# A graph layer on one core: split sums behind the sort, gather waits, and sums per mixer turn

### What does this kernel compute?

```python
def _typed_pass(feat, W, bias, src_idx, dst_idx, etypes, norm_per_edge, n):
    proj = jnp.einsum('ni,rio->rno', feat, W)
    m = proj[etypes, src_idx] + bias
    m = m * norm_per_edge[:, None]
    return segment_sum(m, dst_idx, num_segments=n)
...
m_forward = _typed_pass(feat, Wf, forward_bias, src, dst, etypes, norm_f, n)
m_backward = _typed_pass(feat, Wb, backward_bias, dst, src, etypes, norm_b, n)
...
xn = _layernorm(x, axis=-1)
x = x + gnn(xn, ...) + mix(xn[None], ...)[0]
x = x + ffn(_layernorm(x, axis=-1)[None], ...)[0]
```

### What was edited?

Forward sums from WIDE (the first sum behind the sort) to 399 are all split, not only the odd ones. Gathers 16 to 31 of each direction wait for the one before them on their semaphore, and in the second direction for the sum that frees their buffer, where they waited for one of the first sums of their own direction. The first eight mixer turns take eight sums each, and the other 17 turns share what is left.

```diff
             if GS <= j < RING:
-                G.wait(s_sm, d * TE + j - GS + 1)
-            elif m >= RING:
-                G.wait(s_sm, last_step(m - RING) + 1)
+                e.wait_ge(s_ga[m % GS], 16 * (m // GS))
+            if m >= RING:
+                e.wait_ge(s_sm, last_step(m - RING) + 1)
...
-            if n % 4 == 1 and n + 3 < 2 * TE:
+            if n % 4 == 1 and n + 3 < 2 * TE and not all(i in rank for i in group_of(n + 3)):
                 load_places(n + 3)
...
-            if n % 4 == 1:
-                load_halves(act, high_at, n - 1)
+            if n not in high_at:
+                load_halves(act, high_at, n - n % 4)
...
-            if n % 4 == 1:
-                load_halves(vec, low_at, n - 1)
+            if n not in low_at:
+                load_halves(vec, low_at, n - n % 4)
...
-        LEFT = 40
+        LEFT, FIRST_TURNS = 40, 8
...
-        split = [n for n in range(TE - LEFT) if n % 2 == 1]
+        WIDE = forward_upto(SORTED + 1)
+
+        split = [n for n in range(TE - LEFT) if n % 2 == 1 or n >= WIDE]
...
         def rows_upto(t):
-            return TE - LEFT + (M1E - TE + LEFT) * t // NT
+            return TE - LEFT + FIRST_TURNS * min(t, 8) + (M1E - TE + LEFT - 8 * FIRST_TURNS) * max(0, t - 8) // (NT - 8)
```

More of the change, by code:

```diff
@@ L791, in sum_tile @@
                 pe.matmul(ps[sum_bank(n)][:, 0:C], oh[n % OHS], lo[i % HB], start=False, stop=True).then_inc(s_sm, 1)
-                place.pop(n)
+                place.pop(n, None)
             else:
@@ L874, in halves_upto, with group_of @@
             return min(TE - LEFT, forward_upto(s + 1) + ahead) if s >= 4 else 0
-        split = [n for n in range(TE - LEFT) if n % 2 == 1]
+        WIDE = forward_upto(SORTED + 1)
+        split = [n for n in range(TE - LEFT) if n % 2 == 1 or n >= WIDE]
         rank = {n: i for i, n in enumerate(split)}
-        WIDE = forward_upto(SORTED + 1)
+        def group_of(n):
+            return range(n - n % 4, n - n % 4 + 4)
         def sum_bank(n):
```

### What did one profiled run look like?

One profiled execution on the slowest core, in us unless ns is written; L12 is line 12 of the kernel. 1 busy time (PEld: TensorE's weight loads), 2 busy tenths in 40 slices (PEclk: granted clock), 3 DMA queues, 4 the chain that ended last, 5 costly groups with the idle time before them and its releaser, 6 DMA issues.

```text
span 2044.7 us, 28553 instructions
## 1 busy us (share of the span) xinstructions
PE 1933.8 (95%) x8235; PEld 1330.3 (65%) x8235; DVE 1217.4 (60%) x2687; ACT 679.1 (33%) x1462; POOL 975.4 (48%) x967
## 2 busy tenths in 40 slices
PE   7999999999999999999898889999999499999998
PEld 3446544455555555555554566888888388888897
DVE  4999991068888887555887667555558711111111
ACT  2333333333333333434332222222223722222243
POOL 0000001067777777776567777777752123333332
PEclk9999999999999999999999999999997699999999
DMA  8332235456666666767445454333322754444573
GB/s 296 147 154 99 103 150 210 195 194 198 197 193 199 198 199 197 224 223 255 146 155 165 146 164 135 104 101 99 99 84 83 278 163 111 127 119 117 132 198 74
DMA packets 135875, 328.74 MB, mean 161 GB/s; under 512 B 24592, under 2 KB 66864, under 8 KB 134448
## 3 DMA queue, kind: packets, MB, share of 16 engines
q1 hardware_dynamic: 81744, 201.34, 26.7%
q0 software_dynamic: 50688, 123.79, 22.6%
q10 hardware_dynamic: 3296, 1.80, 0.3%
HBM read 198.13 MB, written 128.71 MB: 160 GB/s over the span
## 4 chain that ended last, share of the span: by engine, by line
PE 80%; DVE 8%; DMA 5%; issue 3%; POOL 2%; ACT 1%; SPq 1%; DVEq 1%; ACTq 0%; POOLq 0%
PE bank L696 29%; PE bank L794 11%; PE bank L2057 10%; PE bank L2068 9%; PE bank L1986 4%; PE bank L1977 4%; DMA arena<-table_bwd,arena 3%; PE bank L603 3%; DVE arena L859 2%; POOL arena L755 2%; PE bank L790 1%; PE bank L1915 1%; DVE arena L415 1%; PE bank L791 1%; DMA table_fwd<-arena 1%
## 5 line engine op out<-in xcount | busy, mean ns | idle before, releaser
L696 PE MATMUL bank<-arena,work 128*128 128x512 f32 x1600 | 733.5, 595 | 2.6 <-ACT arena L689 1.6
L859 DVE TENSOR_TENSOR arena<-arena,bank 128x257 f32 x880 | 369.6, 420 | 242.0 <-PE bank L794 147.7
L755 POOL DMA_INDIRECT arena<-table_fwd,arena x416 | 414.2, 996 | 138.9 <-issue 95.4
L755 POOL DMA_INDIRECT arena<-table_bwd,arena x416 | 399.4, 960 | 157.4 <-PE bank L794 86.9
L696 PEld LDWEIGHTS bank<-arena,work 128*128 128x128 f32 x1600 | 291.8, 190 | 274.7 <-issue 262.8
L794 PE MATMUL bank<-arena,onehot 128*128 x1360 | 398.9, 389 | 30.8 <-DMA arena<-table_bwd,arena 21.5
L689 ACT ACTIVATE arena<-bank 128x512 f32<-128x512 f32 x400 | 238.9, 597 | 485.6 <-PE bank L696 481.5
L794 PEld LDWEIGHTS bank<-arena,onehot 128*128 128x128 f32 x1360 | 235.3, 190 | 113.0 <-issue 91.0
L1801 ACT ACTIVATE arena<-bank,work 128x256 f32<-128x256 f32 (+1 forms) x280 | 120.6, 431 | 285.0 <-PE bank L2057 278.3
L1593 DVE TENSOR_TENSOR xn<-bank,work 128x256 f32<-128x256 f32 x56 | 23.8, 424 | 321.6 <-PE bank L2068 321.6
L1114 POOL DMA_INDIRECT out<-xn,work x56 | 89.5, 1598 | 250.6 <-DVE xn L199 184.0
(11 more groups left out here) (331 smaller groups left out, 1926.1 us busy)
## 6 DMA issues: line engine op xcount, KB each, us to landing
table_fwd<-arena SPq DMA_DIRECT2D x100, 512.0 KB
table_bwd<-arena SPq DMA_DIRECT2D x100, 512.0 KB
arena<-in_W SPq DMA_DIRECT2D x35, 1024.0 KB, 5.4
arena<-in_W SPq DMA_DIRECT2D x2, 4096.0 KB, 13.3
arena<-table_fwd,arena POOLq DMA_INDIRECT x416, 3.2
arena<-table_bwd,arena POOLq DMA_INDIRECT x416, 2.8
work<-x_transposed SPq DMA_DIRECT2D x50, 128.0 KB, 3.9
mix_rows<-arena SPq DMA_DIRECT2D x25, 256.0 KB, 2.5
```

Of the source, the lines that this page charges most:

```text
L696: last = pe.matmul(ps[4 + s % 2][:, :], xT[t % 2][:, k * P:(k + 1) * P], ar(W_off[d] + k * 4096 + c * 512, 512), start=(k == 0), stop=(k = ...
L755: e.indirect_dma_start(msg[m % RING][:, 0:C], None, table[d], bass.IndirectOffsetOnAxis(ap=idx[d][:, j:j + 1], axis=0)).then_inc(s_ga[m % ...
L859: vec.tensor_tensor(to, to, ps[sum_bank(n)][:, 0:W], ALU.add).then_inc(s_ac, 1)
```

### How long did it take before?

| | |
|---|---|
| median of 3 runs | 2046.19 us (2043.16 to 2046.8) |
| profiled execution: its time, its span | 2046.63 us, 2044.7 us |
| TensorE (PE) busy | 1933.8 us, 95% of the span |
| VectorE (DVE) busy | 1217.4 us, 60% |
| ScalarE (ACT) busy | 679.1 us, 33% |
| GpSimd (POOL) busy | 975.4 us, 48% |
| chain that ended last, by engine | PE 80%, DVE 8%, DMA 5%, issue 3% |

### Did it help?

Run time stayed within half a per cent, down by 0.19%.

The changed kernel takes 2042.01 us (median of 24 runs, 2038.92 to 2045.12), the kernel before beside it 2045.45 us. The ratio is 0.9981, with a 95% interval of 0.9973 to 0.9988: about 3.9 us faster (0.0019 x 2045; the medians lie 3.4 us apart), a third of the 13 us that were forecast. The profiled execution has a span of 2042.0 us (before 2044.7 us).

A forecast was written before the change was run, and what follows sets the result against it. The prediction took the stream of gathers to set TensorE's pace: 3 us from the extra split sums and 10 us from the second direction's earlier gathers make 13 us, all reaching the end, so 2033 us, between 2021 and 2043.

The forecast's parts named there:

- The 10 us forecast for the mixer's start: Start of the second direction's gathers: gathers 16 to 31 go 16 sums earlier, and the sums from 400 on end 10 us earlier.
- The split's term, 3 us: Projection slots behind the second direction's sort: 57 more split sums, worth 11 us if TensorE were alone, counted as 3 us.
- this floor of the gathers: Same stretch of 140 us: gathers leave GpSimd at best one per 1.25 us, so 110 of them need 137.5 us.
- a turn of eight costs about 0.9 us more, 0.93 us a sum: Early mixer turns: eight sums take about 0.9 us more than the 6.6 us of a turn of six.
- the 65 sums from 400 to 464 at 60 us: Sums from 400 on, up to the one gather 32 waits for: 60 us, not 70, so 10 us earlier.
- That an earlier stream reaches the end: Behind the mixer's start the gather stream sets TensorE's pace, so all 13 us should reach the end.
- The forecast danger: Projection: ScalarE's copies of every forward row delay evacuations 0.3 us in 62 slots, 19 us lost, about 2052 us; slower 0.09.

### Why was the prediction right in its direction and wrong in its size?

Forecast were 2033 us, 13 us less: 3 us from the extra split sums and 10 us from an earlier start of the second direction's gathers. Measured were 2042.0 us, 3.9 us less (ratio 0.9981).

**The main cause.** The 10 us forecast for the mixer's start stayed away because VectorE held the turns of eight sums: such a turn took 8.3 us, not 7.5 us. With about 1 us of VectorE's work left out of each early turn, turns took 7.6 us and the kernel stood at 0.9960, 4.3 us below the changed kernel. The gain that was measured is of the size of the forecast's small term, the extra split sums: with them alone the kernel is 2.7 us faster (ratio 0.9987, 0.9979 to 0.9996).

**The split's term, 3 us: right.** TensorE's slots fall from 2.38 to 2.19 us as long as rows are at hand, which over 57 more split sums would be 11 us. But GpSimd issues one gather per 1.25 us, and 110 of them already filled 137.5 of 140 us before; the prediction put this floor of the gathers into its sum. After the change ScalarE's copies wait 31.3 us for rows in that stretch (7.7 us before, with half as many copies), and the last 62 slots of the projection took 145.7 us (144.2 us with the split alone) instead of 147.9 us. When every other forward gather there fetched a quarter of its rows, which took 2.4% off the issue pitch, these slots took 141.6 us in the kernel with the split alone, and its ratio went from 0.9987 to 0.9964; the kernel before, with the same edit, didn't move (147.9 us; 1.0006, 0.9996 to 1.0016).

**The step that failed: "a turn of eight costs about 0.9 us more, 0.93 us a sum".** It took the two added sums of a turn at TensorE's price, and with it the 65 sums from 400 to 464 at 60 us. A turn of eight took 8.3 us, where 6.6 + 0.9 = 7.5 us were forecast: each sum also brings VectorE an addition of 0.42 us, 0.63 us from start to start where it waits for the one before, and every fourth a one-hot build of 0.68 us. Two sums more are then about 1.6 us of VectorE's time (estimate: 2 x 0.63 and half of 0.68 us). In one such turn TensorE stood 0.74 us for a PSUM bank and 0.49 us for one-hots. So a sum costs 1.04 us, against 1.09 us in turns of six. Over eight turns that is 6.6 us of the missing 10 us (8 x 0.83). Gather 32 of the second direction waits for the 465th sum, which frees its buffer. From the row-selector matmul of the first turn to this gather it took 70.4 us, not 60, and 71.7 us before; the gather left 1.8 us earlier, about as much as the mixer started earlier. With the reduction and reciprocal behind the query's exponential (0.42 + 0.20 us) and the addition of the self-loop product (0.41 us) left out, it left 4.2 us earlier than in the changed kernel.

**The first two turns.** They took 7.8 and 11.3 us, 2.5 us more than two turns at 8.3 us, which the forecast's even price a sum left out; the kernel before lost 2.2 us in its first three turns of six (21.8 us instead of 19.6 us). Sums 408 to 415 lie in the second turn of eight and need the last forward gathers, which leave until 967.2 us, as before (967.4 us), since GpSimd stood 5.4 us for sum 400, the first of the mixer: four waits of TensorE between 968 and 972 us end with these rows. TensorE's granted clock was 0.70 from 953 to 956 us, behind a stretch of 3 us in which it was busy for 1.55 us, and 0.66 from 972 to 976 us, behind 4 us with 2.30 us busy; both means lie between the levels of 1.2 and 2.4 GHz. The kernel before shows 1.00 (2.4 GHz) in both. Four matmuls of 512 columns took 3.25 us instead of 1.96 us. This hangs on no one part of the change: with the split alone they took 3.61 us, with the shorter waits alone 3.53 us, and with the shorter waits and the turns of eight 1.96 us. How much of it reaches the end wasn't tried.

**The shorter waits: the stop moved.** The gathers of the second direction that used to stand 14.24 us now run on, and its gather 32 stands 18.72 us instead of 5.17 us. With the shorter waits alone the kernel was at 0.9990 (0.9981 to 0.9998); together with the turns of eight at 0.9991 (0.9982 to 1.0000). That the 10 us aren't there is shown; whether 0.4 or 3.9 us came from the shorter waits isn't settled by such intervals, and neither is which part of the change brought how much of the 3.9 us. The traces speak against a gain from the earlier rows as such: from gather 32 to the end it took 1015.2 us with the shorter waits alone and 1015.6 us before.

**That an earlier stream reaches the end: right.** In the traces of all eight kernels the end comes 1014.8 to 1016.1 us behind gather 32, which left between 1019.57 and 1029.03 us. The 4.2 us that less VectorE work a turn won for this gather arrived as 3.7 us of the span.

**The forecast danger didn't come.** ScalarE's copies behind their gathers didn't make the kernel slower; their waits for rows ate most of TensorE's gain.

### What carries over to other kernels?

Before an engine is spared work, look at the issue pitch of what feeds it: a queue that fills 137 of 140 us hands out 3 us, whatever the engine gives up. When more work is moved into a turn, price it on every engine that the turn passes through, and take the largest sum; here two more sums a turn were forecast at 0.9 us of TensorE and cost 1.8 us, since VectorE's additions behind them set the pace. A wait that is taken away is worth what the next wait on the same resource leaves of it. Where several traces are at hand, look for the event that the end follows: here one gather told the span to within about 1 us.

### What did the runs show of the hardware?

A gather's cost on GpSimd hardly depends on its rows: 0.87 us for 32 rows against 0.95 us for 128, and 0.30 us between two in either case.

VectorE's additions into the accumulator, 0.42 us each, start 0.63 us apart where one waits on a semaphore for the one just before it (1005.08 to 1005.71 us): 0.21 us behind its end. The wait alone doesn't explain this, because the reciprocal, which waits in the same way for the reduction just before it, starts 0.45 us behind the start of that reduction of 0.42 us (1004.05 to 1004.50 us). Each addition also has a register operation of 0.057 us ahead of it, for its address; what the rest is stays open. An operation with nothing left to wait for started 0.34 us behind one of 0.43 us (1004.74 to 1005.08 us), so before its end. The Trainium skill (VectorE: DVE Perf Modes, section "The DRAIN you can't avoid") says that eight chained copies took the same time with a semaphore after each as with one after the last. No run here shows that case, since the operations here also wait for the semaphore.
